# Two norms in a row from one set of statistics, and scale and shift of two norms in ScalarE's copies

**Profiler page.** One profiled execution on the slowest core, in us unless ns is written; L12 is line 12 of the kernel. 1 busy time (PEld: TensorE's weight loads), 2 busy tenths in 40 slices (PEclk: granted clock), 3 DMA queues, 4 the chain that ended last, 5 costly groups with the idle time before them and its releaser, 6 DMA issues.

```text
span 1077.3 us, 17458 instructions
## 1 busy us (share of the span) xinstructions
PE 859.2 (80%) x6244; PEld 546.9 (51%) x6244; DVE 623.0 (58%) x1896; ACT 372.4 (35%) x722; POOL 169.1 (16%) x196
## 2 busy tenths in 40 slices
PE   4887878777559398878888988789888788897997
PEld 3454555545247155334555554457545455545675
DVE  4555465655122335567566576566677647568666
ACT  2524325243014043531252632244442216263232
POOL 0017144270636400001001001000101000100100
PEclk9999989999879699999899998899998889999898
DMA  9401010000365320360000360000081000052000
GB/s 331 176 4 49 0 39 1 20 1 0 108 193 154 115 123 2 118 194 1 1 1 2 113 199 12 0 1 2 1 285 37 2 1 1 1 177 57 10 2 10
DMA packets 43171, 68.55 MB, mean 64 GB/s; under 512 B 24349, under 2 KB 33307, under 8 KB 41948
## 3 DMA queue, kind: packets, MB, share of 16 engines
q1 hardware_dynamic: 35355, 65.79, 18.8%
q0 software_dynamic: 5632, 0.77, 0.5%
q10 hardware_dynamic: 2112, 1.05, 0.3%
HBM read 39.56 MB, written 39.26 MB: 73 GB/s over the span
## 4 chain that ended last, share of the span: by engine, by line
PE 52%; DVE 27%; issue 8%; ACT 6%; POOL 5%; DMA 2%; DVEq 0%; SPq 0%; POOLq 0%; ACTq 0%
PE PS L563 10%; PE PS L557 8%; PE PS L540 8%; DVE mx L943 4%; DVE work L944 4%; DVE acc L1076 3%; PE PS L410 3%; POOL rstd L1254 3%; DVE work L941 3%; PE PS L390 2%; DVE stats L840 2%; PE PS L605 2%; PE PS L425 2%; PE PS L419 2%; PE PS L370 2%
## 5 line engine op out<-in xcount | busy, mean ns | idle before, releaser
L540 PE MATMUL PS<-warm_b,ones_b 128*128 128x512 bf16 x872 | 239.9, 402 | 24.7 <-DMA yrows<-made_rows 17.2
L1076 DVE SCALAR_TENSOR_TENSOR acc<-PS,gate,acc 128x128 f32<-128x128 f32 x512 | 143.9, 344 | 131.5 <-PE PS L563 131.4
L563 PEld LDWEIGHTS PS<-late,land 128*128 128x128 f32 x1024 | 139.9, 201 | 87.6 <-issue 86.7
L1254 POOL TENSOR_TENSOR rstd<-ve,half 128x2 f32<-128x2 f32 x64 | 43.8, 701 | 787.5 <-DVE ve L845 787.5
L563 PE MATMUL PS<-late,land 128*128 128x128 f32 x1024 | 144.4, 287 | 15.8 <-DVE acc L1076 15.7
L557 PE MATMUL PS<-xT,late 128*128 128x512 f32 x256 | 144.2, 648 | 10.1 <-ACT land L743 8.1
L540 PEld LDWEIGHTS PS<-warm_b,ones_b 128*128 128x128 bf16 x872 | 85.2, 103 | 106.7 <-issue 55.0
L743 ACT ACTIVATE land<-PS 128x512 f32<-128x512 f32 x128 | 77.0, 602 | 143.3 <-PE PS L557 143.3
L1261 POOL DMA_INDIRECT taken_rows<-tab,dest x96 | 94.0, 979 | 88.8 <-DVE dest L1016 61.1
L682 ACT ACTIVATE work<-work 128x1024 f32<-128x1024 f32 x48 | 51.0, 1063 | 143.3 <-DVE work L944 143.3
L638 ACT ACTIVATE xT<-PS 128x256 f32<-128x256 f32 x48 | 18.5, 385 | 177.5 <-PE PS L319 177.5
(11 more groups left out here) (176 smaller groups left out, 1069.8 us busy)
## 6 DMA issues: line engine op xcount, KB each, us to landing
relbuf<-big SPq DMA_DIRECT2D x16, 1016.0 KB, 4.5
work<-in_w SPq DMA_DIRECT2D x24, 352.0 KB
big<-relbuf SPq DMA_DIRECT2D x32, 256.0 KB, 4.2
made_rows<-yrows SPq DMA_DIRECT2D x4, 1536.0 KB, 15.6
yrows<-made_rows SPq DMA_DIRECT2D x8, 768.0 KB, 6.6
ctx<-in_ctxT SPq DMA_DIRECT2D x16, 256.0 KB
late<-taken_rows SPq DMA_DIRECT2D x8, 402.0 KB, 7.1
taken_rows<-yrows SPq DMA_DIRECT2D x2, 1536.0 KB, 7.6
```

Source lines behind the costliest of these rows:

```text
L540: mm(bank(bk), ones_b[:], warm_b[:], start=True, stop=True)
L563: last = mm(PS[:, output[(e - 1) % n], t * D:(t + 1) * D], he[:, (e - 1) % 2, t * P:(t + 1) * P], values[:, e - 1, :], start=True, stop=True)
L1076: last = V.scalar_tensor_tensor(acc[:, t, :], PS[:, output[(e - 1) % n], t * D:(t + 1) * D], gate[:, t, e - 1:e], acc[:, t, :], ALU.mult, ...
L1254: G.tensor_tensor(rstd[:, slot, :], ve[:, slot, :], half[:], ALU.pow).then_inc(sem("rstd_ready"), 1)
```

**Timings so far.**

| what | value |
|---|---|
| time, median of 3 runs (1076.48 to 1079.89) | 1079.88 us |
| profiled execution: its own time | 1079.14 us |
| profiled execution: span | 1077.3 us |
| TensorE matmul busy | 859.2 us (80%) |
| VectorE busy | 623.0 us (58%) |
| ScalarE busy | 372.4 us (35%) |
| GpSimd busy | 169.1 us (16%) |
| mean granted TensorE clock | 0.932 |
| chain of waits: TensorE, VectorE, issue, ScalarE, GpSimd | 52%, 27%, 8%, 6%, 5% |
| ScalarE's copy of a transpose, 128x256 (L638), mean | 385 ns |

**Reference program.**

```python
def _layernorm(x, axis=-1, eps=1e-05):
    m = jnp.mean(x, axis=axis, keepdims=True)
    v = jnp.var(x, axis=axis, keepdims=True)
    return (x - m) / jnp.sqrt(v + eps)
...
x = _layernorm(x + _L1_xattn_ref(x, ctx_1024, ...), axis=-1)     # first norm: x
x = _layernorm(x + _L1_ffn_ref(x, ...), axis=-1)
# inside _L1_ffn_ref, src is that x:
    x = _layernorm(src, ln1_g, ln1_b)                             # second norm of the same row, gain and shift
    q, k, v = x @ wq, x @ wk, x @ wv
    ...                                                           # attention with relative positions
    src = src + attn_out
    x2 = _layernorm(src, ln2_g, ln2_b)                            # a norm with gain and shift
    sel = jax.nn.sigmoid(x2 @ sel_w)
    ...                                                           # top 4 of 32 experts, relu
    return src + moe_out
```

**Patch.** For the first of the two norms in a row, `dve_twice` takes the place of two calls of `dve_ln`. The second norm has mean 0 and the variance v/(v+eps) of the first, so both powers come from the same statistics: the row for the transposes is (x-m) * ((1+eps) v + eps^2)^-0.5, and x itself is (x-m) * (v+eps)^-0.5, made afterwards. Gain and shift of this norm and of the later one (`g1`, `b1`, `g2`, `b2`) are no longer applied by VectorE; they become per-partition columns, and ScalarE applies them in its copies of the transposed rows. They leave the table of broadcast rows and join that of columns.

```diff
-COLS = ["s0q", "s0k", "x0q", "x0k", "x1q", "x1k"]
+COLS = ["s0q", "s0k", "x0q", "x0k", "x1q", "x1k", "g1", "b1", "g2", "b2"]
-ROWB = ["s0v", "x0v", "x0o", "x1v", "x1o", "g1", "b1", "g2", "b2"]
+ROWB = ["s0v", "x0v", "x0o", "x1v", "x1o"]
...
-        def act_xT(a, use, s, bk, dst=xT):
+        def act_xT(a, use, s, bk, dst=xT, affine=None):
             _, tk = mine(s)
             once(a, sem("xT_mm"), use, s)
+            if affine is not None:
+                act(dst[:, tk], bank(bk)[:, 0:SW], ACT.Identity, bias=bc["b" + affine], scale=bc["g" + affine])\
+                    .then_inc(sem("xT_ready"), 1)
+                return
             act(dst[:, tk], bank(bk)[:, 0:SW], ACT.Copy).then_inc(sem("xT_ready"), 1)
...
-            act_xT(a, use_xT(g, 2), s, c)
+            act_xT(a, use_xT(g, 2), s, c, affine="1")
 
             for j in range(2):
-                act(ctx2[...], bank(c)[...], ACT.Copy)\
+                act(ctx2[...], bank(c)[...], ACT.Identity,
+                    bias=bc["b1"], scale=bc["g1"])\
                     .then_inc(sem("ctx_self"), 1)
...
-            act_xT(a, use_xT(g, 3), s, c, xT2)
+            act_xT(a, use_xT(g, 3), s, c, xT2, affine="2")
...
-        def dve_ln(ch, done, s, src, dst, gain=None, shift=None):
+        def dve_ln(ch, done, s, src, dst):
...
-            if gain is not None:
-                yield from ch.step(last)
-                yield from ch.step(V.tensor_tensor(dst[:, tl, :], dst[:, tl, :], bcast(gain, 1, ST), ALU.mult))
-                last = V.tensor_tensor(dst[:, tl, :], dst[:, tl, :], bcast(shift, 1, ST), ALU.add)
             last.then_inc(done, 1)
+
+        def dve_twice(ch, g, s):
+
+            n = ch.ask()
+            slot = n % RING
+            for t in range(ST):
+                last = V.bn_stats(stats[:, ST * s + t, :], x[:, ST * s + t, :])
+            yield from ch.step(last, apart=True)
+            for t in range(ST):
+                last = V.bn_aggr(mv[:, slot, t, :], stats[:, ST * s + t, :])
+            yield from ch.step(last)
+            V.tensor_scalar(ve[:, slot, :], mv[:, slot, :, 1], 1.0 + EPS, EPS * EPS, ALU.mult, ALU.add).then_inc(sem("ve_ready"), 1)
+            yield "step"
+
+            first = ch.ask()
+            V.tensor_scalar(ve[:, first % RING, :], mv[:, slot, :, 1], EPS, None, ALU.add).then_inc(sem("ve_ready"), 1)
+            ch.eng.wait_ge(sem("rstd_ready"), ch.asked(n))
+            for t in range(ST):
+                i = ST * s + t
+                last = V.tensor_scalar(o[:, i, :], x[:, i, :], mv[:, slot, t, 0:1], rstd[:, slot, t:t + 1], ALU.subtract, ALU.mult)
+            last.then_inc(X1("ln_ready"), 1)
+            yield "step"
+
+            once(ch.eng, X1("ln_ready"), use_cross(g, 0), s)
+            ch.eng.wait_ge(sem("rstd_ready"), ch.asked(first))
+            for t in range(ST):
+                i = ST * s + t
+                last = V.tensor_scalar(x[:, i, :], x[:, i, :], mv[:, slot, t, 0:1], rstd[:, first % RING, t:t + 1],
+                                       ALU.subtract, ALU.mult)
+            last.then_inc(sem("x1_done"), 1)
...
             def finish(proj):
                 yield from ch.step(V.tensor_tensor(x[:, tl, :], proj, x[:, tl, :], ALU.add))
-                yield from dve_ln(ch, sem("x1_done"), s, x, x)
-
-                once(d, sem("x1_done"), g, s)
-                yield from dve_ln(ch, X1("ln_ready"), s, x, o, br["g1"], br["b1"])
+                yield from dve_twice(ch, g, s)
             yield from dve_cross(d, ch, X1, use_cross(g, 0), s, finish)
             yield
 
             def finish_rel(proj):
 
                 d.wait_ge(sem("out_done"), g * 16 + 16)
+                once(d, sem("x1_done"), g, s)
                 yield from ch.step(V.tensor_tensor(src2[:, tl, :], proj, x[:, tl, :], ALU.add))
-                yield from dve_ln(ch, R1("ln_ready"), s, src2, o, br["g2"], br["b2"])
+                yield from dve_ln(ch, R1("ln_ready"), s, src2, o)
```

More of the change, by code:

```diff
@@ L722, in act_second @@
             yield from act_cross(a, X1, use_cross(g, 0), s)
-            act_xT(a, use_xT(g, 2), s, c)
+            act_xT(a, use_xT(g, 2), s, c, affine="1")
             for j in range(2):
-                act(ctx2[:, SB * s:SB * s + SB, j, :], bank(c)[:, 0:SW].rearrange("p (b k) -> p b k", b=SB), ACT.Copy)\
+                act(ctx2[:, SB * s:SB * s + SB, j, :], bank(c)[:, 0:SW].rearrange("p (b k) -> p b k", b=SB), ACT.Identity,
+                    bias=bc["b1"], scale=bc["g1"])\
                     .then_inc(sem("ctx_self"), 1)
@@ L1341 @@
         m["r" + n] = a[f"L1_ffn_w{n}"]
-    rows = {"s0v": bq[2], "x0v": a["L0_xattn_bv"], "x0o": a["L0_xattn_bo"], "x1v": a["L1_xattn_bv"], "x1o": a["L1_xattn_bo"],
+    rows = {"s0v": bq[2], "x0v": a["L0_xattn_bv"], "x0o": a["L0_xattn_bo"], "x1v": a["L1_xattn_bv"], "x1o": a["L1_xattn_bo"]}
+    cols = {"s0q": bq[0], "s0k": bq[1], "x0q": a["L0_xattn_bq"], "x0k": a["L0_xattn_bk"],
+            "x1q": a["L1_xattn_bq"], "x1k": a["L1_xattn_bk"],
             "g1": a["L1_ffn_ln1_g"], "b1": a["L1_ffn_ln1_b"], "g2": a["L1_ffn_ln2_g"], "b2": a["L1_ffn_ln2_b"]}
-    cols = {"s0q": bq[0], "s0k": bq[1], "x0q": a["L0_xattn_bq"], "x0k": a["L0_xattn_bk"],
-            "x1q": a["L1_xattn_bq"], "x1k": a["L1_xattn_bk"]}
     data = {
```

**Estimate beforehand.** The prediction took VectorE's chain of the two norms, not its total work, as the bound where the change acts. Terms: 10.9 + 4.6 - 1.2 = 14.3 us, from 1079.9 to about 1065.5 us, range 1060 to 1072 us.

**Outcome.** The edit saved 1.5% of the run time.

| | before | changed |
|---|---|---|
| median, us | 1078.18 (4 runs, 1074.27 to 1079.89) | 1061.98 (4 runs, 1058.35 to 1063.72) |
| ratio, 95% interval | | 0.985 (0.9809 to 0.9892) |
| profiled execution: own time, span | 1079.14, 1077.3 | 1063.12, 1061.1 |
| mean granted clock in it | 0.932 | 0.934 |

The account below looks back on a forecast made before the run.

Parts of the forecast that it names:

- one wait named wrongly: Before the experts' value matmuls, ScalarE's eviction at 933.89 us would end last, letting them start at about 934.1 us.
- at the two norms: Shorter VectorE chain ahead of the value matmuls, and in group 0 ahead of the fillers' bound: together 10.9 us less.
- The two norms, groups 1 to 3: Expert accumulation on VectorE ends near 933.7 us and value matmuls start earlier: 2.8 us less per group.
- Group 0: At the two norms of the group without an expert, fillers bound the gain at perhaps 2.5 us.
- The last norm, which loses gain and shift from its path: Scale and shift leave its path: about 1.4 us in three groups and 0.4 us in one, together 4.6 us.
- one group of four as hidden by fillers at the lower clock: At the last norm, 14 fillers taking 4.92 us at a lower clock hide the gain; 0.4 us counted there.
- Slower copies on ScalarE, with bias and scale: ScalarE's copies become activations with bias and scale: 0.1 us more each, 0.3 us per group, 1.2 us in all.
- The way to a slower kernel that was named: Less idle between matmuls drops mean clock to about 0.90, costing 19 us, ending near 1085 us; slower by over 0.3%: 0.02.

**Why the prediction came out right, with one wait named wrongly and some sizes off.**

The measured change is 16.2 us faster (0.985, interval 0.9809 to 0.9892); 14.3 us were forecast, and the measured 1062.0 us lies in the range of 1060 to 1072 us. At equal clock the change is worth an estimated 13.4 us. The total is nearer to the forecast than its parts: at the two norms 13.8 us came where 10.9 were forecast, 1.4 of them from the clock, and at the last norm 4.1 instead of 4.6 us; 3.3 us of loss and 1.5 us of gain elsewhere were in no term. That these nearly cancel is luck.

**The main cause.** VectorE works through one program in order, and in it the accumulation of the experts' output stands behind the norms of the next group of rows. In the last group its input was written by 926.77 us, and it started at 935.65, right behind both norms. TensorE waits for that accumulation before the experts' next value matmuls; meanwhile it runs 24 fillers, matmuls whose output is not used. With one round of statistics and without gain and shift the accumulation comes earlier, and the start of those matmuls, counted from the first filler, falls from 9.86 to 6.49 us. With one set of statistics, and gain and shift left on VectorE, it was 7.68 us (kernel 1067.95 against 1077.67 us); with gain and shift on ScalarE, and two sets of statistics, 8.81 us (1068.98 us). So they give about two thirds and one third of that stretch. With 8 of 24 fillers left out of the changed kernel it stayed at 6.49 us, so it is the norms and not the fillers that set it.

**The two norms, groups 1 to 3: forecast 2.8 us each, measured 3.37 us where the clock was the same.** Here the forecast named the wrong wait. It let ScalarE's eviction of an expert's hidden block (the output of the expert's first product, which the value matmuls read) end last, at 933.9 us on the time axis of the kernel before. The value matmuls need the block before that one: in the changed kernel they start at 923.31, while the eviction runs from 923.06 to 923.66. What still ends last is the accumulation, 0.29 us behind TensorE's own work. In one group the stretch from the addition ahead of the norms to the first projection matmul shrank by 4.78 us, since TensorE had also run at a clock of 0.54 to 0.60 there before.

**Group 0: forecast 2.5 us, measured 2.30 us.** No expert runs beside the first of the four groups of rows, and the fillers bound the gain of the transposes, counted from the addition ahead of the norms, at 2.79 us (8.20 to 5.41); slower copies took 0.49 us back. With 8 fillers fewer the transposes start at 3.68 us.

**The last norm, which loses gain and shift from its path: forecast 4.6 us, measured 4.1 us.** The forecast took one group of four as hidden by fillers at the lower clock, at 0.4 us; it was two, at 0.57 and 0.53 us, and the other two gave 1.50 us each. In one of these groups the clock fell to 1.2 GHz while TensorE was busy for 0.74 of 2 us, and stayed there into the fillers; where such a stretch falls differed between the two kernels.

**Slower copies on ScalarE, with bias and scale: forecast 1.2 us in all, measured about 0.9 us, and at other places.** The groups of ScalarE by shape in the changed kernel, 829 to 1000 us, show copies with per-partition bias and scale beside plain ones:

```profile
L639 ACT ACTIVATE xT<-PS,bcol 128x256 f32<-128x256 f32 x4 | 2.3, 566 | 6.7 <-PE PS L319 6.7
L730 ACT ACTIVATE ctx<-PS,bcol 128x256 f32<-128x256 f32 x4 | 2.0, 569 | 0.0
L642 ACT ACTIVATE xT<-PS 128x256 f32<-128x256 f32 x4 | 1.5, 383 | 15.5 <-PE PS L319 15.5
```

One costs 0.18 us more, not 0.1; back to back it is 0.5 instead of 0.33 us. The Trainium skill ("ScalarE: Activation LUTs", section "What ACT_TABLE_LOAD costs") adds about 93 ns for each per-partition pointer operand, and lets activations overlap by about 93 ns back to back. An estimate from its figure is 186 ns for two operands, and the trace agrees with 183 ns (566 against 383); the overlap here was 0.11 to 0.13 us (two of 569 ns in 1.01 and 1.03 us). On the path it was nothing at the two norms of groups 1 to 3, where expert matmuls fill the time (transpose to projection matmul 2.44 us before and after), 0.49 us in group 0, where TensorE waits 0.57 us for them, and 0.03, 0.10, 0.09 and 0.18 us at the last norm of groups 0 to 3 (first transpose to first routing matmul), which is inside its 4.1 us.

**What the sum left out.** Between the two norms and the last one, group 0 took 2.1 us longer and the others 0.4 us each. In group 0 1.6 us of it is a stretch in which the granted clock was down in the changed kernel alone (0.50 from 468 to 470 us): eight score matmuls took 1.99 instead of 1.09 us, and the matmuls just ahead of them lost 0.7 us. Of the 0.4 us, 0.27 us is the step from the aggregate to the small addition in the experts' norm, where VectorE now waits 0.17 us for itself; its cause stays open. The 1.5 us of gain are mostly eight fillers behind the last norm of group 3, 3.24 us before with the clock down and 1.89 us now. The way to a slower kernel that was named, a mean clock that falls because TensorE is idle less, did not come: 0.932 before, 0.934 after, and at two places of the changed kernel where the clock fell TensorE had been idle and not busy (busy for none of the 2 us from 464 to 466, for 0.74 of the 2 us from 648 to 650).

**What to carry to other kernels.**

When TensorE waits for something that has no data from the code you shorten, look at what stands behind that code in the engine's order: here a norm held up the experts, and every step off the norm paid there. Two norms in a row share their statistics, and gain and shift are nearly free in a copy that has to be made anyway, as long as nobody waits for that copy. Before a gain is counted, check which value the waiting instruction needs, this round's or the last one's, and what else ends just before it; fillers that were hidden behind a long wait become the bound once it is short.

**What the runs showed of the hardware that was not expected.**

- The time of one and the same kernel follows its mean granted clock closely. The runs of the kernel before range from 1082.18 us at 0.926 to 1073.27 us at 0.937; with gain and shift alone on ScalarE they range from 1074.32 us at 0.931 to 1054.09 us at 0.953. One per cent of clock goes with 0.7 to 0.8% of the time, so a gain of 1% is read more safely from stretches of the trace than from single times. The Trainium skill ("TensorE: Matmul & The Clock Gate", section "Part 1: The HAM clock gate (the "warmup" mystery)") holds that the clock has a half and a full level; the stretches at 0.50 and 1.00 agree.
- The store of a group's output, issued 2.9 us ahead of the addition that must wait for it in the changed kernel (985.99 to 988.87), was early enough there. In the one run with 10 instead of 14 fillers ahead of the last norm it was late: the addition came 4.5 us after the issue (649.11 to 653.62) and 4.2 us (986.19 to 990.37). The store was issued 3.4 us ahead of those fillers (652.50), so the trace doesn't show them as the cause, which stays open.
- A dependent step on VectorE cost 0.17 us of waiting in some places and none in others with the same instructions.
